# The maximum of the attention scores as the bias of the exponential, a head at a time

## The diff under test

VectorE's reduction now writes the maximum with its sign turned (`negate=True`). ScalarE waits for that reduction instead of for GpSimd, and takes the exponential of a group in four instructions of 128 columns, one a head, each with the head's column of `mx4` as its bias. GpSimd's subtraction and its semaphore go.

```diff
@@ -1073,13 +1073,6 @@
                     else:
                         nc.gpsimd.tensor_tensor(r[:], r[:], rtmp[:], ALU.add).then_inc(done, 1)
 
-                def subtract(b, n):
-
-                    pool.wait_ge(s_max, b.at(8, n + 1))
-                    nc.gpsimd.tensor_tensor(sm4[n % 4][:], sm4[n % 4][:],
-                                            bc(mx4[n % 4][:].rearrange("p (h a) -> p h a", a=1), [P, 4, P]),
-                                            ALU.subtract).then_inc(sub_pool, 1)
-
                 def gate_half(b, i, normed=None):
 
                     hs = slice(16 * i, 16 * i + 16)
@@ -1123,9 +1116,6 @@
                             rotate(b0, 1, u - 2, k_out, (k_hi, k_lo), k_rot)
                         if b3 and u == 3:
                             rstd_of(b3)
-                        if b1 and u >= 4:
-                            subtract(b1, 2 * (u - 4))
-                            subtract(b1, 2 * (u - 4) + 1)
                         if following and u == 5:
                             low_x(pool, following)
                         if b0 and u == 6:
@@ -1138,12 +1128,8 @@
                 run_steps(pool, 5, step, begin=1, end=LAST)
                 gate_half(bJ, 1)
                 low_rows(bI)
-                for n in range(6):
-                    subtract(bL, n)
                 gate_half(bK, 0)
                 gate_half(bK, 1)
-                subtract(bL, 6)
-                subtract(bL, 7)
                 rstd_of(bJ)
                 gate_half(bL, 0, 2)
                 gate_half(bL, 1, 4)
@@ -1159,8 +1145,12 @@
                 nc.scalar.activation(tg[:], tg[:], ACT.Tanh).then_inc(tanh_done, 1)
 
                 def exps(b, n):
-                    act.wait_ge(sub_pool, b.at(8, n + 1))
-                    nc.scalar.activation(sm4[n % 4][:], sm4[n % 4][:], ACT.Exp).then_inc(exp_done, 1)
+
+                    act.wait_ge(s_max, b.at(8, n + 1))
+                    for j in range(4):
+                        ins = nc.scalar.activation(sm4[n % 4][:, j, :], sm4[n % 4][:, j, :], ACT.Exp,
+                                                   bias=mx4[n % 4][:, j:j + 1])
+                    ins.then_inc(exp_done, 1)
 
                 def copy_pT(b, n, at=None):
                     at = n if at is None else at
@@ -1350,7 +1340,7 @@
                             .then_inc(s_free, 1)
                     for n in groups:
                         dve.wait_ge(s_free, b.at(8, n + 1))
-                        nc.vector.tensor_reduce(mx4[n % 4][:], sm4[n % 4][:], AX, ALU.max).then_inc(s_max, 1)
+                        nc.vector.tensor_reduce(mx4[n % 4][:], sm4[n % 4][:], AX, ALU.max, negate=True).then_inc(s_max, 1)
 
                 def adapter_max(b, u):
                     dve.wait_ge(s_done, b.at(NG, 2 * u + 2))
```

More of the change, by code:

```diff
@@ L942, in build @@
                      "ctx_split rope_link q_hi k_hi ak_hi q_lo k_lo ak_lo tq_done tk_done ta_done st_act st_dve "
-                     "s_done s_free s_max a_max sub_pool m_parts mT_done mT_out exp_done t_done t_out pv_done o_out bt_done norm_link "
+                     "s_done s_free s_max a_max m_parts mT_done mT_out exp_done t_done t_out pv_done o_out bt_done norm_link "
                      "norm_done otr_done otr_hi otr_lo wo_done p3_x p3_done")
@@ L948, in build @@
              ctx_split, rope_link, q_hi, k_hi, ak_hi, q_lo, k_lo, ak_lo, tq_done, tk_done, ta_done, st_act, st_dve,
-             s_done, s_free, s_max, a_max, sub_pool, m_parts, mT_done, mT_out, exp_done, t_done, t_out, pv_done, o_out, bt_done, norm_link,
+             s_done, s_free, s_max, a_max, m_parts, mT_done, mT_out, exp_done, t_done, t_out, pv_done, o_out, bt_done, norm_link,
              norm_done, otr_done, otr_hi, otr_lo, wo_done, p3_x, p3_done) = (
```

## What the kernel has to compute

```python
q, k, v = (split_heads(hidden_states @ W, q_len) for W in (Wq, Wk, Wv))
q = q * cos + _rotate_half(q) * sin
k = k * cos + _rotate_half(k) * sin
scores = einsum('bhqd,bhkd->bhqk', q, k) * inv_sqrt_d + attention_mask
w = softmax(scores.astype(float32), axis=-1)          # the own scores
attn_output = einsum('bhqk,bhkd->bhqd', w, v)
a_scores = einsum('bhqd,bhkd->bhqk', q, a_k) * inv_sqrt_d
a_scores = tanh(gate) * softmax(a_scores, axis=-1)    # the adapter's
attn_output = attn_output + einsum('bhqk,bhkd->bhqd', a_scores, a_v)
return attn_output @ Wo
```

## Baseline

| | before |
|---|---|
| median of 3 runs | 1063.94 us |
| the profiled execution | 1062.57 us |
| its span | 1060.8 us |
| TensorE busy (matmuls) | 881.4 us, 83% |
| VectorE busy | 763.5 us, 72% |
| ScalarE busy | 674.9 us, 64% |
| GpSimd busy | 543.4 us, 51% |
| mean granted clock of TensorE | 0.93 |

### One profiled run, no edit

One profiled execution on the slowest core, in us unless ns is written; L12 is line 12 of the kernel. 1 busy time (PEld: TensorE's weight loads), 2 busy tenths in 40 slices (PEclk: granted clock), 3 DMA queues, 4 the chain that ended last, 5 costly groups with the idle time before them and its releaser, 6 DMA issues. The chain is left out here.

```text
span 1060.8 us, 25113 instructions
## 1 busy us (share of the span) xinstructions
PE 881.4 (83%) x8708; PEld 524.4 (49%) x8732; DVE 763.5 (72%) x1531; ACT 674.9 (64%) x1174; POOL 543.4 (51%) x616
## 2 busy tenths in 40 slices
PE   4766788999985899999999999999999998825920
PEld 3443344444442356556655666566556555514710
DVE  5898788888861467777777778777777777574527
ACT  5886956767652377767766776777677767602610
POOL 2452472000027466567666756775676664525740
PEclk9887899999998799999999999999999999966965
DMA  9973020000007311011001110110010010036669
GB/s 317 376 239 109 1 80 1 0 0 0 0 1 267 122 36 32 8 47 47 28 22 44 35 35 20 45 35 25 30 45 25 20 37 15 12 130 201 213 234 384
DMA packets 56497, 87.97 MB, mean 83 GB/s; under 512 B 7153, under 2 KB 29681, under 8 KB 55409
## 3 DMA queue, kind: packets, MB, share of 16 engines
q1 hardware_dynamic: 50288, 70.35, 19.5%
q0 software_dynamic: 3840, 12.59, 3.6%
q10 hardware_dynamic: 2304, 4.20, 1.0%
HBM read 59.06 MB, written 27.79 MB: 82 GB/s over the span
## 5 line engine op out<-in xcount | busy, mean ns | idle before, releaser
L1079 POOL TENSOR_TENSOR sm<-sm,mx 128x512 f32<-128x512 f32 x128 | 130.4, 1040 | 125.5 <-DVE mx L1353 125.5
L1170 ACT ACTIVATE pT<-bank 128x512 f32<-128x512 f32 x256 | 139.3, 601 | 28.2 <-PE bank L1557 23.1
L1348 DVE TENSOR_TENSOR sm<-bank,amask 128x512 f32<-128x512 f32 x128 | 82.3, 684 | 55.2 <-PE bank L1543 54.5
L1358 DVE TENSOR_REDUCE mxa<-bank 128x4 f32<-128x512 f32 x128 | 82.1, 682 | 16.3 <-PE bank L1543 15.9
L649 POOL TENSOR_TENSOR rr<-sc,root 128x1 f32<-128x1 f32 x16 | 8.8, 551 | 163.1 <-DVE sc L751 163.1
L262 PE MATMUL bank<-attn_w,xTp 128*128 128x512 f16 x192 | 75.8, 395 | 10.0 <-ACT qkf L1181 7.5
L1585 PE MATMUL bank<-pT,vaug 128*32 128x128 f32 x2048 | 82.5, 279 | 0.4 <-ACT pT L1170 0.4
L1163 ACT ACTIVATE sm<-sm 128x512 f32<-128x512 f32 x128 | 77.1, 636 | 7.7 <-POOL sm L1079 7.3
L1353 DVE TENSOR_REDUCE mx<-sm 128x4 f32<-128x512 f32 x128 | 81.2, 676 | 0.0
L263 PE MATMUL bank<-attn_w,xTp 128*128 128x512 f16 x192 | 75.3, 392 | 0.0
L264 PE MATMUL bank<-attn_w,xTp 128*128 128x512 f16 x192 | 75.0, 391 | 0.0
(11 more groups left out here) (291 smaller groups left out, 2386.0 us busy)
## 6 DMA issues: line engine op xcount, KB each, us to landing
yrows<-oad SPq DMA_DIRECT2D x32, 256.0 KB, 3.0
attn_w<-yrows SPq DMA_DIRECT2D x16, 512.0 KB, 8.6
w_raw<-experts_dram SPq DMA_DIRECT2D x16, 288.0 KB, 2.9
wsplit<-w_two SPq DMA_DIRECT2D x16, 288.0 KB, 2.1
w_all<-wsplit SPq DMA_DIRECT2D x2, 2304.0 KB, 12.5
x<-x_dram SPq DMA_DIRECT2D x16, 256.0 KB, 6.3
ctxT<-ctxT_dram SPq DMA_DIRECT2D x16, 256.0 KB, 4.5
raw<-ffn_gate_dram SPq DMA_DIRECT2D x4, 1024.0 KB, 8.8
```

The costliest lines, as they stand in the source:

```text
L1079: nc.gpsimd.tensor_tensor(sm4[n % 4][:], sm4[n % 4][:], bc(mx4[n % 4][:].rearrange("p (h a) -> p h a", a=1), [P, 4, P]), ALU.subtract).the ...
L1170: nc.scalar.activation(pT[at % 4][:].rearrange("p h q -> p (h q)"), bank[BP[n % 2]][:], ACT.Copy if n < 8 else ACT.Exp).then_inc(t_out, 1)
L1348: nc.vector.tensor_tensor(sm4[n % 4][:], bank[BS[n % 2]][:].rearrange("p (h k) -> p h k", h=4), bc(amask[b.p][:].rearrange("p (a k) -> p a ...
L1358: nc.vector.tensor_reduce(mxa[:, e, 4 * u:4 * u + 4], bank[BS[e]][:].rearrange("p (h k) -> p h k", h=4), AX, ALU.max)\
```

## Expected

TensorE was taken to set the attention stage's pace, busy 39.39 of 40 us. ScalarE's added 5 us a batch, less 1.7 idle and some absorption, left 2.7; times 16 gave 43 us more, so 1107 us, range 1077 to 1145.

## On the chip

Run time went up by 3.7%.

| | before | after |
|---|---|---|
| median | 1063.8 us (4 runs, 1063.18 to 1064.13) | 1101.53 us (4 runs, 1101.01 to 1104.54) |
| ratio to before | | 1.0373, 95% interval 1.035 to 1.0395 |
| span of the profiled execution | 1060.8 us | 1102.8 us |
| ScalarE busy | 674.9 us | 748.9 us |
| GpSimd busy | 543.4 us | 415.1 us |

The change costs 37.7 us. GpSimd is relieved of 128 us, ScalarE has 74 us more to do. The kernel after has its lines renumbered: the exponential is L1151, the copy to `pT` L1160, TensorE's transposes of the exponentials L1560.

A forecast was written before the change was run, and what follows sets the result against it.

The forecast's parts named there:

- The subtraction on GpSimd is not time taken off the end: Attention stage: removing GpSimd's 1.04 us subtraction 128 times does not shorten the kernel; ScalarE waited only 7.3 us for it.
- Eight small exponentials take 2.4 us where two wide ones took 1.15: ScalarE, attention stage: eight biased 128-column exponentials take 2.4 us, about 1.25 more a pair and 5 more a batch.
- 5 less 1.7 us of idle time, 2.7 us a batch reach TensorE: ScalarE's nearly full half-step: 5 us added less 1.7 idle pushes 3.3 a batch into TensorE, taken as 2.7 after absorption.
- Times 16: Attention stage: all 16 batches are charged 2.7 us each, 43 us together.
- The exponentials get done no sooner: ScalarE, attention stage: exponentials start about 1 us sooner after their maximum, gaining half a microsecond where ScalarE is late anyway.
- The strongest way to the other side: Not slower: free bias, exponentials every 0.2 us, 2.2 us more a batch, about 1063 us; within 0.2% 0.06, faster 0.06.

## Review

### Why the prediction was right in its total, and wrong in two terms

The prediction was 1107 us, with a range of 1077 to 1145; the kernel took 1101.53 us, 37.7 more than before where 43 were forecast. The direction, the engine and the place of the cost were right. Two terms of the sum were off in opposite directions: a step was charged 2.7 us and lost 2.0, and the ends of the pipeline were charged as ordinary steps and lost more. That the total came out within 6 us is in part luck.

**The main cause.** The change gives ScalarE about 5 us more work a batch, and all of it lands in the half of each pipeline step where ScalarE had only 2.66 us of idle time. The exponentials of two groups stand together there, four such pairs a step, and a pair takes 2.45 us where it took 1.15, or 1.3 where the two stood apart. What does not fit into the idle time delays TensorE, which paced the stage: it was busy for 472 of the 480 us from 400 to 880. With as much ScalarE time added in the loop as plain copies behind the unchanged exponentials, the kernel took 1085.96 us and a step grew by 1.55 us, of the 2.0 of the change; with the same copies in the other half of the step it took 1068.87 us and a step grew by 0.34.

**"The subtraction on GpSimd is not time taken off the end."** Right. With the subtraction gone and one wide exponential with one bias a group (the first head's maximum for all four heads), the kernel took 1065.05 us (ratio 0.9998 to 1.0031), although ScalarE no longer waited for the subtraction at all. With the subtraction kept and four pieces without a bias it took 1075.84 us, with the subtraction gone and two pieces with a bias 1075.87; in both a pair takes 1.70 us.

**"Eight small exponentials take 2.4 us where two wide ones took 1.15."** Right: 2.44 to 2.48 us. The estimate took 398 ns from an exponential of 129 columns with a bias elsewhere in the kernel; the new ones take 409 on average. The runs split the 1.30 us: four pieces without a bias take 1.70 us a pair (0.55 more) and cost 11 to 13 us in all (1075.84 us); the bias takes the other 0.75, 0.09 us an instruction, and the remaining 25 us go with it. The first part costs less for each microsecond, probably because the idle time absorbs it first. The Trainium skill, page "ScalarE: Activation LUTs", section "What ACT_TABLE_LOAD costs", gives an activation of N columns 186 ns + 0.833 N, about 93 ns more for each operand of one value a partition, and an overlap of about 93 ns between neighbours; an estimate from these figures is 386 ns for a small exponential with a bias, and 293 ns from one to the next in a row. The trace agrees within 6%: the mean duration is 409 ns, and in a row one follows the other every 291 ns (2.44 us for eight, less the last one's overlap of 0.11).

**"5 less 1.7 us of idle time, 2.7 us a batch reach TensorE."** This term, what is left of the added 5 us once the idle time has taken its share, was too high: a step of the loop grew by 2.0 us (36.21 to 38.21). The share taken was about right. The prediction took off 1.7 us of idle time between the first and the last pair, and 0.6 more by judgement, 2.3 in all; in the stretch from the `vaug` copy ahead of the pairs to the `oT` copy behind them ScalarE's idle time fell from 2.66 to 0.27 us, by 2.4. What was too high was the 5: ScalarE's busy time there grew by 4.53 us, and 2.14 were left. The four pairs themselves took 4.93 us more in that step (9.84 against 4.91); where pauses close up, neighbouring instructions overlap, and that probably gives back the difference.

**"Times 16."** This step was wrong the other way. Sixteen times the 2.0 us of a step are 32, but the batches were not alike. Twelve steps in mid-loop account for 24.0 us of the 42.0 between the two profiled spans (the medians differ by 37.7); the last batches lose 10.0 us and the first ones 8.0. With four biased exponentials for the last two batches alone and one elsewhere, the kernel took 1073.36 us, 8 to 10 us more than with one a group everywhere, for 8 of 64 pairs. At the end of the pipeline TensorE has less other work (before the change it was busy there for 67.69 us of 77.69): over the last batches it waited 9.3 us for exponentials in the kernel after, up to 1.9 at once, against 4.0 us before, up to 1.5 at once; in the loop no such wait was over 0.6 us. Its mean granted clock over these batches fell from 1.00 to 0.94. In the first batches, from 325 us to the first of the twelve steps, TensorE waited 4.5 us for exponentials after and 0.8 before, and this part grew by 7.6 us; with the plain copies in place of the longer exponentials it grew by 5.8. So most of it is ScalarE's time there too, though no run changed the first batches alone.

**"The exponentials get done no sooner."** Right in direction: over the whole program TensorE's transposes waited 32.7 us for the exponentials, where they had waited 4.7 us before. Their being late probably costs something of its own: plain copies of nearly the same length behind unchanged exponentials cost 1.55 us a step and not 2.0.

**The strongest way to the other side** needed a free bias and a small exponential every 0.2 us. The second half of it was true: without a bias they follow each other every 0.2 us, in 1.70 us a pair. Even so the kernel took 1075.84 us, and not the 1063 that the prediction gave for that case; that kernel still had the subtraction, but the one without it and with pairs of the same length took 1075.87. So 2.2 us more a batch, against 2.66 of idle time, cost 0.5 us a step, probably because the idle time does not all lie next to the added work; no run showed that.

### What to carry to other kernels

Count what a change adds to an engine in the part of the pipeline step where it lands: ScalarE was busy for only 73% of the loop, and the same 5 us of copies a step cost 6 us in all in one half of the step and 23 in the other. Splitting one instruction into four for the sake of a per-partition operand pays a fixed cost four times, here 0.09 us for each instruction and 0.09 more for its operand; that can be worth it only where the engine has idle time next to it, or where the instruction that is saved was waited for. Price the ends of a pipeline by themselves: here 8 pairs at its end cost 8 to 10 us, where an even share would have been 4.5.

### What the runs showed of the hardware

The prediction had no term for a loss of clock at the end. The kernel after, around the projection of the last but one batch, in windows of 5 us (length, busy time of TensorE, its weight loads, VectorE, ScalarE and GpSimd, then TensorE's granted clock) and in TensorE's timeline:

```profile
940.00:945.00 5.00, 3.45 (x47) 2.11 (x45) 2.67 (x6) 3.95 (x12) 1.34 (x2) 0.84 0.01 3
945.00:950.00 5.00, 5.00 (x43) 2.62 (x42) 3.06 (x6) 2.19 (x4) 1.34 (x2) 0.50 0.00 0
950.00:955.00 5.00, 3.12 (x29) 1.50 (x27) 1.84 (x6) 2.38 (x8) 0.55 (x1) 0.98 0.00 0
```

```profile
949.11 0.63 PE L264 MATMUL bank<-attn_w,oTp 128*128 128x512 f16 x1
949.54 0.63 PE L262 MATMUL bank<-attn_w,oTp 128*128 128x512 f16 x1
949.97 0.50 PE L263 MATMUL bank<-attn_w,oTp 128*128 128x512 f16 x1
950.31 0.38 PE L264 MATMUL bank<-attn_w,oTp 128*128 128x512 f16 x1
950.52 0.38 PE L262 MATMUL bank<-attn_w,oTp 128*128 128x512 f16 x1
```

At the granted clock of 0.50 (1.2 GHz) the 512-column products start every 0.43 us, at 1.00 (2.4 GHz) every 0.21 to 0.22. Before the fall TensorE had waited 0.73 and 0.43 us for the exponentials of two groups; before the change the same products ran at 0.38 us each throughout, at a granted clock of 1.00. Pauses of well under 1 us each thus stood ahead of the fall. That the longer waits for exponentials caused it is likely and not shown: the clock fell in the last batches of the kernel with one biased exponential a group too (0.96 on average), where these waits were hardly longer than before (4.3 against 4.0 us). The Trainium skill, page "TensorE: Matmul & The Clock Gate", section "What's actually happening", describes the lower level as the default that activity releases. The trace fits that: the clock fell in a stretch in which TensorE was busy for 3.45 us of 5, and was back after one in which it was busy for all 5. Of the 10.0 us that the last batches lose, 4.9 are TensorE's busy time for the same work (67.69 to 72.55 us as the profile models it, at a mean clock of 1.00 and 0.94) and 5.1 its pauses (10.00 to 15.09 us).
